# A four-layer graph network on one core: the attention layer's stages regrouped, and the source rows' last layer split up between dense steps

## What was changed

- Second layer: source blocks 3 and 4 are normalized on two lanes ahead of the scores, so two blocks are left on the one lane; there, a block is turned ahead of the score matmuls that precede it.
- The scan ahead and the scan back of the maximum (and of the sum) start from the same input and share one exchange of carries; they are joined by a maximum (or added, less the input). The reciprocal becomes exp(-ln) on ScalarE.
- The first of the four groups of attention stages spreads straight from the attention in SBUF with fp32 selectors; the cut into bf16 parts and its trip through DRAM go on beside it, and the later groups wait for it.
- Last layer: the dense pieces start after the source rows are stored. Each source block's final runs on one lane, in pieces between 20 dense steps; four finals come first, then rows and finals alternate, then rows alone. The masks are scanned two pieces at a time within each block of rows. Buffers change to make this possible (dense lanes in `rest`, output in S, row stores from T2).

```diff
+MID = 5
...
-FILL = (10, 10, 30, 50, 50, 50, 50)
+FILL_FINAL, FILL_ROWS = 5, 10
...
+AT_HEAD = 4
+def tail_order():
+    for b in range(AT_HEAD):
+        yield "final", b
+    for b in range(NB):
+        yield "rows", b
+        if AT_HEAD + b < NB:
+            yield "final", AT_HEAD + b
...
+            for b in range(EARLY, MID):
+                step(b % 2, "turn_in", "turn", 0, b)
+                step(b % 2, "ln", "local", 0, b)
             step(0, "score", "score")
-            for b in range(EARLY, NB):
+            for b in range(MID, NB):
                 step(1, "turn_in", "turn", 0, b)
                 step(1, "ln", "local", 0, b)
             step(0, "score_src", "score_src")
...
-            for b in range(NB):
-                step(b % 2, "mlp", "last", 0, b)
-                step(b % 2, "final", "final", 0, b)
     before["dense", 2] = [Count(*now[l]) for l in range(2)]
-    for b in range(NB):
-        step(1, "from_row4", "from4", b)
+    for kind, b in tail_order():
+        if kind == "final":
+            step(1, "mlp", "last", 0, b)
+            step(1, "final", "final", 0, b)
+        else:
+            step(1, "from_row4", "from4", b)
...
-        lanes = [[[t[:, (4 * l + i) * DW:(4 * l + i + 1) * DW] for i in range(4)] for l in range(DL)] for t in (T1, S)]
+        lanes = [[[t[:, (4 * l + i) * DW:(4 * l + i + 1) * DW] for i in range(4)] for l in range(DL)] for t in (T1, rest)]
...
-            return lanes[i >= DENSE[2][0]][i % DL]
+            return lanes[i >= DENSE[1][0]][i % DL]
...
-        r4_buf = [T1[:, i * N4:(i + 1) * N4] for i in range(2)]
+        r4_buf = [T2[:, i * N4:(i + 1) * N4] for i in range(2)]
...
-                elif b == 1:
-                    for l in range(2):
-                        pool.wait_ge(dve_n[l], before["final", 0, NB - 2 + (l + NB) % 2].dve + 2)
                 for i, m in tiles(b):
                     gather(g4_buf[b % 2][:, i * ROW8:(i + 1) * ROW8], row8, jI, m, g4[b % 2])
             for l in range(DL):
                 pool.wait_ge(dst_[l], 16 * dense_blocks(l))
-            put(0, final_s, sU, range(NB))
+            put(0, S, sU, range(NB))
...
+            def first_final(b):
+                act_relu(1, before["last", 0, b].pe + 1, HB[0][:, :], 0, bg_c[:, 0:1])
+                dense_some(2, 2 * FILL_FINAL)
+                n = before["final", 0, b]
+                wait_pe(1, n.pe + 1)
+                one(nc.scalar.activation(HB[0][:, :], ps[1][0][:, 0:W], ACT.Square), 1)
+                dense_some(2, FILL_FINAL)
+                act.wait_ge(dve_n[1], n.dve + 1)
+                one(nc.scalar.activation(inv_f[:, :], inv_f[:, :], ACT.Ln, bias=eps_c, scale=1.0 / F), 1)
+                act.wait_ge(act_n[1], n.act + 2)
+                one(nc.scalar.activation(inv_f[:, :], inv_f[:, :], ACT.Exp, scale=-0.5), 1)
+                dense_some(2, FILL_FINAL)
+            def rows_in(b):
+                n = before["from4", b]
+                for v, (o, f) in enumerate(((T1, ACT.Relu), (D, ACT.Copy))):
+                    wait_pe(1, n.pe + v + 1)
+                    one(nc.scalar.activation(blk(o, b), ps[1][v][:, 0:W], f), 1)
+                dense_some(2, 2 * FILL_ROWS)
...
+            act.wait_ge(sum_rdy, 1)
+            nc.scalar.activation(sm_, sm_, ACT.Ln).then_inc(sum_inv, 1)
+            act.wait_ge(sum_inv, 1)
+            nc.scalar.activation(sm_, sm_, ACT.Exp, scale=-1.0).then_inc(sum_inv, 1)
...
+            for b in range(EARLY, MID):
+                turn_src(b, b % 2)
+            local(0, range(EARLY, MID), T2, cen)
...
-            for back in range(2):
-                carries_packed(back)
+            carries_packed()
             q = 0
-            for b in range(EARLY, NB + 1):
-                for k in ((EARLY - 2, EARLY - 1) if b == EARLY else (b - 1,)):
-                    pe.wait_ge(dve_n[k % 2 if k < EARLY else 1], before["local", 0, k].dve + 1)
+            for b in range(MID, NB + 1):
+                for k in ((MID - 2, MID - 1) if b == MID else (b - 1,)):
+                    l = k % 2 if k < MID else 1
+                    pe.wait_ge(dve_n[l], before["local", 0, k].dve + 1)
                 pe.wait_ge(act_n[0], n.act + 1)
+                if b < NB:
+                    turn_src(b, 1)
                 while (q + 1) * SW <= b * W:
                     r = mm(ps[0][0], wSc[:, 0, q, :], blk(S, q, SW), start=q == 0, stop=q == SUB - 1)
                     q += 1
                 if b < NB:
-                    turn_src(b, 1)
                     local(0, (b,), T2, cen, 1)
             r.then_inc(pe_n[0], 1)
-            for back in range(2):
-                carries_packed(back)
+            carries_packed()
             first = [before["msg", 1, l] for l in range(2)]
             def spread(l, g):
                 k, h = divmod(g, HEADS)
-                mm(ps[l][0], wSel[:, h, :], parts[:, 2 * k + l, :]).then_inc(pe_n[l], 1)
-            pe.wait_ge(parts_in, 16 * PARTS * C)
+                if k == 0:
+                    mm(ps[l][0], wDir[:, HEADS * l + h, :], sc_).then_inc(pe_n[l], 1)
+                else:
+                    pe.wait_ge(parts_in, 16 * PARTS * C)
+                    mm(ps[l][0], wSel[:, h, :], parts[:, 2 * k + l, :]).then_inc(pe_n[l], 1)
+            pe.wait_ge(att_rdy, 1)
...
-            for b in range(NB):
-                pe_mlp(b % 2, before["last", 0, b], 0, blk(S, b))
-                pe_final(b % 2, before["final", 0, b], blk(S, b), AB[b % 2])
-            for b in range(NB):
-                dense_some(2, FILL[b])
+            def first_final(b):
+                n = before["last", 0, b]
+                begin(1, n)
+                mm(ps[1][0], wX[:, 0, :], blk(S, b)).then_inc(pe_n[1], 1)
+                dense_some(2, FILL_FINAL)
+                pe.wait_ge(act_n[1], n.act + 1)
+                mm(ps[1][1], wG[:, 1, :], HB[0][:, :]).then_inc(pe_n[1], 1)
+                dense_some(2, FILL_FINAL)
+                pe_final(1, before["final", 0, b], blk(S, b), X3[0])
+                dense_some(2, 2 * FILL_FINAL)
+            def rows_in(b):
                 n = before["from4", b]
                 begin(1, n)
                 pe.wait_ge(dve_n[1], n.dve + 1)
                 turn_tiles(1, 0, lambda k: HB[1][:, k * P:(k + 1) * P])
                 pe.wait_ge(dve_n[1], n.dve + 2)
                 turn_tiles(1, 1, lambda k: X3[1][:, k * P:(k + 1) * P])
+                dense_some(2, 2 * FILL_ROWS)
+            for kind, b in tail_order():
+                if kind == "final":
+                    first_final(b)
+                else:
+                    rows_in(b)
...
+            def packed_all(o, i, largest):
                 none = NEG if largest else 0.0
                 ops = (ALU.add, ALU.max) if largest else (ALU.mult, ALU.add)
+                fwd, bwd = ns8, ne8
                 if largest:
-                    lift(mask, tm_)
-                    mask = tm_
-                link(v.tensor_tensor_scan(o[:, d], mask[:, d], i[:, d], none, *ops))
-                v.tensor_scalar(ends[:, 0:F], e32[:, :], o[:, at], None, ALU.mult)
-                link(v.tensor_copy(ctmp, prod[:, at]))
-                link(v.tensor_scalar(ends[:, F:2 * F], e32[:, :], ctmp, None, ALU.mult))
+                    link(lift(ns8, tm_))
+                    link(lift(ne8, sm_))
+                    fwd, bwd = tm_, sm_
+                link(v.tensor_tensor_scan(o, fwd, i, none, *ops))
+                link(v.tensor_tensor_scan(tm_[:, ::-1], bwd[:, ::-1], i[:, ::-1], none, *ops))
+                v.tensor_scalar(ends[:, 0:F], e32[:, :], o[:, SW - 1:SW], None, ALU.mult)
+                link(v.tensor_scalar(ends[:, 2 * F:3 * F], e32[:, :], tm_[:, 0:1], None, ALU.mult))
                 shifts[0] += 1
                 dve.sem_inc(cr_rdy, 1)
+                if largest:
+                    link(v.tensor_tensor(o, o, tm_, ALU.max))
+                else:
+                    link(v.tensor_tensor(o, o, tm_, ALU.add))
                 dve.wait_ge(cr_mm, shifts[0])
-                link(v.tensor_copy(run[:, 0:2 * F], pc[0:HEADS, 0:2 * F]))
+                link(v.tensor_copy(run[:, 0:4 * F], pc[0:HEADS, 0:4 * F]))
                 dve.sem_inc(cr_used, 1)
                 if largest:
-                    lift(run[:, F:2 * F], run[:, F:2 * F])
-                first = 3 * F if back else 2 * F
-                link(v.memset(run[:, first:first + 1], none))
-                r = run[:, 2 * F:3 * F] if back else run[:, 2 * F + 1:3 * F + 1]
-                link(v.tensor_tensor_scan(r[:, d], run[:, F:2 * F][:, d], run[:, 0:F][:, d], none, *ops))
+                    for a in (F, 3 * F):
+                        link(lift(run[:, a:a + F], run[:, a:a + F]))
+                v.memset(run[:, 4 * F:4 * F + 1], none)
+                v.memset(run[:, 6 * F - 1:6 * F], none)
+                v.tensor_tensor_scan(run[:, 4 * F + 1:5 * F], run[:, F:2 * F - 1], run[:, 0:F - 1], none, *ops)
```

(165 more changed lines are left out.)

## The program it belongs to

```python
x = _layernorm(x + _L0_gnn_ref(x, edge_index, edge_attr_16, ...))   # edge MLP, summed at src
x = _layernorm(x + _L1_gnn_ref(x, edge_index, w, fc_w, fc_b, bias)) # attention with 4 heads:
#   e = leaky_relu(a_src[:, src] + a_dst[:, dst] + fc_b[0], negative_slope=0.2)
#   e = exp(e - segment_max(e, src)[src]);  att = e / segment_sum(e, src)[src]
#   mean over heads of segment_sum(att * hp[:, dst, :], src) + bias
x = _layernorm(x + _L2_gnn_ref(x, src, dst, edge_weight, weight))   # weighted sum, then a product
x = _layernorm(x + _L3_gnn_ref(x, edge_index, edge_attr_32, ...))   # only the fifth of its steps reaches the result:
#   out = relu(relu((1 + eps) x W1 + segment_sum(relu(x[src] + ea), dst) W1 + b1) W2 + b2)
return x
```

## The kernel as it stood

| | |
|---|---|
| median of 3 runs | 2371.63 us (2366.31 to 2383.45) |
| the profiled execution's own time | 2377.25 us |
| span in the profile | 2375.5 us |
| busy: TensorE (PE) | 983.2 us, 41% |
| busy: VectorE (DVE) | 1242.0 us, 52% |
| busy: ScalarE (ACT) | 508.3 us, 21% |
| busy: GpSimd (POOL) | 1497.1 us, 63% |
| DMA, mean over the span | 53 GB/s |

### Profiler output for the unedited kernel

How to read it: one execution, slowest core, us unless ns; L and a number is a source line. 1 busy time by engine, 2 the same in 40 slices (tenths; PEclk the granted TensorE clock), 3 DMA queues, 4 the chain that set the end, 5 groups by cost and what they waited for, 6 DMA issues and landing times.

```text
span 2375.5 us, 13496 instructions
## 1 busy us (share of the span) xinstructions
PE 983.2 (41%) x3694; PEld 571.5 (24%) x3694; DVE 1242.0 (52%) x2400; ACT 508.3 (21%) x888; POOL 1497.1 (63%) x1462
## 2 busy tenths in 40 slices
PE   0101012755435675375655566437766266200000
PEld 0000001322313442133233434324444133100000
DVE  8777977767867722458352632477676722000000
ACT  0100000311115631101342232135555022000000
POOL 7777677777777675001770077677770777777777
PEclk9999999876668997688887788867778588555555
DMA  3741122221202220001111106123330000000000
GB/s 100 288 135 46 37 49 42 39 47 20 82 20 75 75 65 9 11 9 56 30 47 54 55 12 148 54 63 100 101 104 32 22 12 11 12 11 11 11 11 11
DMA packets 129349, 125.61 MB, mean 53 GB/s; under 512 B 79500, under 2 KB 99600, under 8 KB 129016
## 3 DMA queue, kind: packets, MB, share of 16 engines
q0 software_dynamic: 46208, 37.50, 7.9%
q1 hardware_dynamic: 43746, 58.29, 7.4%
q10 hardware_dynamic: 39312, 28.91, 4.0%
HBM read 59.44 MB, written 65.95 MB: 53 GB/s over the span
## 4 chain that ended last, share of the span: by engine, by line
POOL 33%; PE 26%; DVE 15%; issue 15%; ACT 8%; DMA 3%; POOLq 0%; ACTq 0%; DVEq 0%; SPq 0%
POOL out L566 17%; POOL big L556 13%; PE ps L908 12%; ACT big L715 4%; DVE big L1583 3%; PE ps L974 2%; PE ps L971 2%; PE ps L979 2%; POOL work L561 2%; PE ps L980 2%; POOL upd L566 2%; DVE rest L1424 1%; ACT work L679 1%; PE ps L936 1%; DVE rest L1425 1%
## 5 line engine op out<-in xcount | busy, mean ns | idle before, releaser
L561 POOL DMA_INDIRECT work<-table,from x132 | 146.7, 1111 | 352.8 <-issue 229.3
L566 POOL DMA_INDIRECT out<-rest,src_end x196 | 202.6, 1034 | 133.9 <-DMA out<-big 71.9
L556 POOL DMA_INDIRECT big<-in_x,src_id x196 | 206.3, 1053 | 67.5 <-issue 67.5
L556 POOL DMA_INDIRECT big<-attN,edge_id x196 | 194.3, 991 | 72.2 <-issue 60.9
L556 POOL DMA_INDIRECT big<-in_x,big x200 | 195.4, 977 | 61.7 <-issue 61.7
L566 POOL DMA_INDIRECT out<-big,dst_end x196 | 192.5, 982 | 66.1 <-issue 64.7
L1020 PE MATMUL ps<-ident,rest 128*128 128x128 f32 x160 | 48.3, 425 | 367.8 <-DVEq L1417 365.1
L1678 DVE SCALAR_TENSOR_TENSOR big<-ps,cols,work 128x896 f32<-128x896 f32 x42 | 48.3, 1151 | 270.5 <-ACT work L684 270.5
L1424 DVE TENSOR_TENSOR rest<-rest 128x128 f32<-128x128 f32 (+1 forms) x510 | 171.3, 336 | 17.6
L1425 DVE TENSOR_TENSOR rest<-rest 128x128 f32<-128x128 f32 (+1 forms) x510 | 165.9, 325 | 0.0
L556 POOL DMA_INDIRECT big<-row,src_row x112 | 118.4, 1058 | 51.5 <-issue 46.9
(11 more groups left out here) (318 smaller groups left out, 2495.1 us busy)
## 6 DMA issues: line engine op xcount, KB each, us to landing
row<-work SPq DMA_DIRECT2D x7, 1792.0 KB
big<-in_x ACTq DMA_DIRECT2D x49, 256.0 KB, 3.0
out<-big ACTq DMA_DIRECT2D x49, 256.0 KB, 2.1
table<-work SPq DMA_DIRECT2D x21, 448.0 KB, 2.5
attN<-big SPq DMA_DIRECT2D x8, 988.8 KB
work<-upd SPq DMA_DIRECT2D x14, 448.0 KB, 3.4
row<-big SPq DMA_DIRECT2D x7, 896.0 KB, 7.9
big<-in_x,big POOLq DMA_INDIRECT x200, 3.7
```

What stands on the lines that cost most here:

```text
L556: nc.gpsimd.indirect_dma_start(out=o, out_offset=None, in_=t, in_offset=bass.IndirectOffsetOnAxis(ap=index[:, m:m + 1], axis=0)).then_inc( ...
L561: nc.gpsimd.indirect_dma_start(out=o, out_offset=None, in_=t, in_offset=bass.IndirectOffsetOnAxis(ap=index[:, m:m + 1], axis=0), bounds_ch ...
L566: nc.gpsimd.indirect_dma_start(out=t, out_offset=bass.IndirectOffsetOnAxis(ap=index[:, m:m + 1], axis=0), in_=i, in_offset=None, bounds_ch ...
```

## Measured

New time over old: 0.9685, so faster.

The changed kernel took 2301.01 us (2299.15 to 2302.32), beside 2376.39 us for the kernel before in the same runs: a ratio of 0.9685, 95% interval 0.9644 to 0.9726, 75 us less. The profiled execution has a span of 2299.9 us.

What follows compares the result with a forecast made beforehand. Attention and last layer were taken to lie on the chain that sets the end, output writes waiting for the last dense store at 1847 us. 2371.6 - 43 - 45 = 2284 us; likeliest 2286, range 2255 to 2322 us.

Steps and rivals of the forecast that it cites:

- 43 and 45 us: Second layer's attention, 43 us less in all; last layer, 45 us less.
- Source blocks on two lanes, turn hidden: Attention: two of four 16 us source blocks taken ahead on two lanes, turn hidden behind score matmuls; 20 us less.
- the 14 of the estimate: Attention: the two source blocks taken ahead on two lanes, estimated at about 7 us each.
- The trip through DRAM: Attention: the parts' trip holds the chain 24.7 us; the first group of stages now runs beside it; 15 us net.
- The fp32 spreads: Attention, first group of stages: fp32 spreads cost about 10 us more than the bf16 ones.
- Reciprocal and exchanges: Attention: the 5.1 us reciprocal gives way to two short activations and two exchanges of carries go; 8 us less.
- The last layer: Finals, masks and dense stage from 1456 to 1843 us: work stays but is merged, 340 us for 387, 45 us less.
- The strongest counter-case: Last layer: finals stall dense lanes 15 us per block, stage 416 us; attention gains little; about 2395 us; slower: 0.02.
- filling and these waits: Last layer: 15 to 20 us for filling and waits for gathered rows of the last blocks, within the 340 us.

## Looking back

### Why the prediction was right in its outcome, and which of its sizes were off

The forecast was 2286 us (2255 to 2322) and the kernel took 2301: the direction and the range held, and the gain of 75 us came from the two places named, 37 us in the second layer and 36 us in the last (in the profiles another 4.8 us lies ahead of all that was changed, and 2.2 us is lost between the two). With the second layer's edits alone the kernel took 2345.9 us (0.982 of the kernel before) and with the last layer's alone 2339.3 us (0.983), and each trace shows the shortened stretch of its own part and the old length of the other. The main cause of the gain is that waits went while the work stayed: over the whole span VectorE and TensorE are each busy only 8 us less (1242 to 1234 and 983 to 975 us). The forecast of 43 and 45 us was too high in both. "The stretch" of the second layer, below, runs from the last normalized destination block to the end of the first group of attention stages.

**Source blocks on two lanes, turn hidden: forecast 20 us, measured 13.4.** The step took the gain mainly from two lanes (about 18 of the 20 us) and little from turning a block, on TensorE, ahead of the score matmuls. With blocks 3 and 4 put back on the one lane, the stretch grew by only 3.5 us (121.3 to 124.8). The two blocks ahead cost 17.8 us on two lanes (875.7 to 893.5), not the 14 of the estimate, and the five blocks' score matmuls, of which two blocks' stood between the one-lane blocks earlier, now stand ahead of block 5, 8.2 us in one piece. With the turn put behind the score matmuls again as well, the stretch was 10.3 us longer still. So the sizes came out the other way round in this order of undoing. They do not divide the 13.4 us: the 10.3 us was measured with four blocks on the one lane where the changed kernel has two, and two lanes with the turn left behind was not tried. Of the 10.3 us, 4.0 is TensorE idle for longer, about the four pauses of 1.05 us for ScalarE's copy of each turned block; 6.3 is TensorE busy for longer with the same 219 matmuls, and that the order of the turn causes this is not shown.

**The trip through DRAM: the row was misread.** The forecast took 24.7 us of "issue" on the chain for the trip. That is TensorE's idle time, and the rows of VectorE and of the DMA queue under it, in the kernel before, tell what filled it:

```profile
994.82 5.05 DVE L1845 RECIPROCAL big<-big 128x784 f32<-128x784 f32 x1
999.91 0.97 DVE L1846 TENSOR_TENSOR big<-big 128x784 f32<-128x784 f32 x1
1000.92 0.57 DVE L1848 CAST big<-big 128x784 bf16<-128x784 f32 x1
...
1003.13 0.98 DVE L1851 TENSOR_TENSOR big<-big 128x784 bf16<-128x784 f32 x1
```

```profile
1004.14 0.32 SPq L494 DMA_DIRECT2D att_parts<-big  x1
1006.99 4.33 SPq L499 DMA_DIRECT2D big<-att_parts  x12
```

```profile
1018.16 1.23 PE L908 MATMUL ps<-big,rest 48*128 48x512 bf16 x3 [25.00 <-issue]
```

The trip is 14.0 us (1004.1 to 1018.2); the reciprocal, the product and the cut are the rest, so the reciprocal was counted twice. The fp32 spreads, priced at 10 us more, lengthened the first group by 4.6 (20.5 to 25.1 us). From the traces, direct spreading brings 14.0 + 3.2 (cut) - 4.6 = 12.6 us; with the spreads put back behind the trip the stretch grew by 10.4 us. The forecast had 15. In the profile of that run 6.7 of the 10.4 us came back between the stretch and the last layer, where TensorE got a clock of 0.84 instead of 0.82, so what this step is worth at the end of the kernel stays open.

**Reciprocal and exchanges: forecast 8 us, measured 10.9.** The reciprocal's 5.1 us became 1.8 on ScalarE, 3.3 less; the joined scans of the maximum took 4.2 us less (15.0 to 10.8) and those of the sum 3.4 less (13.4 to 10.0). Trip, reciprocal and exchanges together were forecast at 23 us and came to 23.5 by the traces: the errors cancelled, which was luck.

**The last layer: forecast 45 us, measured 36.3.** (The forecast's own 387 less 340 us is 47, not 45.) That the work would be merged and not removed held: VectorE's 257 us became 253. The strongest counter-case, finals that stall the dense lanes until the stage takes 416 us, did not come about. The step that was too small is the wait for gathers. GpSimd's 196 gathers ran nearly without a pause, 1458 to 1731 us, 1.40 us each, and VectorE stood still for the last of them (start and length in us; in brackets the idle time and what ended it):

```profile
1718.77 0.68 DVE L1463 TENSOR_TENSOR rest<-ps,inverse 128x512 f32<-128x512 f32 x1
1733.98 2.09 DVE L1870 TENSOR_TENSOR work<-big 128x896 f32<-128x896 f32 x2 [14.52 <-DMA big<-row,src_row]
```

I had allowed 15 to 20 us for filling and these waits together. With every second gather left out, the stretch from the first store of source rows to the first output write fell from 381.2 to 366.5 us, 14.7 us for a wait of 14.5, and VectorE waited for no gather. So the main cause of the gain in this layer is that finals, masks and dense pieces share the engines' time, and what cut it short is GpSimd's stream. Counted from the first dense load, VectorE is busy 247 of 356 us, and without half the gathers 246 of 341; the forecast had 249 of 340. Which of finals and masks gave more was not tried, and the change of buffers was not tried by itself.

What lies behind the first output write stayed as forecast: 528 us before and after. The second layer's gain reached the end but for some 2 us: the profile with the last layer's edits alone spans 2334.1 us and that with both parts 2299.9, 34 us less for a stretch that is 37 us shorter. It comes through because the stream of gathers starts behind the updates of the third layer and moves with them (1495.6 to 1458.2 us).

### What to carry to other kernels

A row of "issue" on the chain is an engine's idle time, not the price of what one thinks it waits for: read the other engines and the queues over the same microseconds before taking it off. When stages are merged, look at the engine whose order is fixed (here the gathers on GpSimd): its first start plus its count times its pitch is a floor that the merged work can run into. Try a reordering that lets one engine copy while another multiplies before adding a second lane: here, with the turn ahead, the second lane brought only 3.5 us more. And follow a gain to the end: part of one stretch's gain was lost in the next.

### What the runs showed of the hardware

The same matmuls got different clocks in two runs that differ in one thing: whether a source block is turned ahead of four score matmuls or behind them, with the blocks on one lane. The windows of the third block's centring matmuls (they subtract the mean over the features), first with the turn ahead, then behind; the granted clock is the third number from the end:

```profile
934.90:938.30 3.40, 3.38 (x9) 1.48 (x7) 0.00 (x0) 0.00 (x0) 0.00 (x0) 0.94 0.00 0
```

```profile
937.00:942.30 5.30, 5.22 (x8) 2.24 (x8) 0.00 (x0) 0.01 (x1) 0.00 (x0) 0.62 0.02 3
```

With the turn ahead, TensorE had worked without a pause since 931.3 us, and the centring matmuls ran at 0.94 of full speed, nearly all of the time at the 2.4 GHz level. With it behind, there was a pause of 1.05 us for ScalarE's copy ahead of them, and they ran at 0.62, most of the time at the 1.2 GHz level, and took 1.85 us longer. The eight score matmuls behind the last block are the same in both runs, and VectorE waited 2.99 us for them in the one and 5.69 us in the other.

This pair alone would suggest that the order sets the clock; the other rows do not bear that out. In the other three blocks with the turn behind, the centring matmuls stood behind the same pause of 1.05 us and took 3.25 us at a granted clock of 1.00; in the last block they were slower with the turn ahead (3.81 us at 0.83). And the last eight score matmuls took 2.90 us in the changed kernel, but 4.59 us with every second gather left out and 4.59 us with the second layer's edits alone, where the second layer is the same. What the two runs show is a sum: the same 219 matmuls kept TensorE busy 79.4 us in the one and 85.7 us in the other. I take most of these 6.3 us for clock; what set it is not shown.

The Trainium skill, TensorE: Matmul & The Clock Gate, "Part 1: The HAM clock gate", says that the throttled state is the default and that activity releases it. With the turn behind, the four score matmuls behind a wait of about 3.3 us were granted 0.50 or 0.51 in three blocks, and the centring matmuls behind them more, 1.00 in two of these and 0.62 in the third; these rows agree with it.
